# A recommendation tower on eight cores: how the 64 results of each core leave for memory

**Profile.** One profiled execution on the slowest core, in us unless ns is written; L12 is line 12 of the kernel. 1 busy time (PEld: TensorE's weight loads), 2 busy tenths in 40 slices (PEclk: granted clock), 3 DMA queues, 4 the chain that ended last, 5 costly groups with the idle time before them and its releaser, 6 DMA issues.

```text
span 147.9 us, 1435 instructions; the slowest of 8 cores (140.9 to 147.9 us)
## 1 busy us (share of the span) xinstructions
PE 125.4 (85%) x511; PEld 100.3 (68%) x511; DVE 98.2 (66%) x109; ACT 80.5 (54%) x75; POOL 8.3 (6%) x9
## 2 busy tenths in 40 slices
PE   0950699999999979999999999989969999999500
PEld 0940534787888856888888898866758888788400
DVE  1844079803699747999999849866667959780200
ACT  0030277216866689998558498527496557652000
POOL 6300026300000000000000000000000000000000
PEclk9999569888888888888888888888875688888875
DMA  4899999999999999999999999999999478000000
GB/s 86 218 231 343 343 361 344 290 303 325 322 347 363 317 333 347 338 343 333 329 280 311 344 344 297 335 356 333 348 336 325 151 237 279 17 0 0 0 0 0
DMA packets 11478, 38.86 MB, mean 263 GB/s; under 512 B 1008, under 2 KB 1712, under 8 KB 11440
## 3 DMA queue, kind: packets, MB, share of 16 engines
q1 hardware_dynamic: 10608, 36.19, 74.3%
q0 software_dynamic: 576, 2.10, 4.6%
q10 hardware_dynamic: 288, 0.49, 1.8%
HBM read 38.78 MB, written 0.00 MB: 262 GB/s over the span
## 4 chain that ended last, share of the span: by engine, by line
PE 62%; DMA 20%; ACT 5%; DVE 5%; issue 2%; ACTq 0%; POOLq 0%; DVEq 0%
PE acc L340 42%; DMA w_raw<-wo 12%; DMA e_rows<-table,mine_idx 7%; PE acc L378 6%; PE tps L355 5%; PE tps L349 4%; DVE w_lo L657 3%; ACT w_hi L489 3%; PE acc L315 2%; DMA ints_i<-ints 2%; PE acc L429 1%; PE acc L467 1%; ACT rows_b L499 1%; PE tps L363 1%; ACT rows_a L580 0%
## 5 line engine op out<-in xcount | busy, mean ns | idle before, releaser
L657 DVE TENSOR_TENSOR w_lo<-w_raw,w_hi 128x2048 fp32r<-128x2048 f32 (+1 forms) x33 | 68.2, 2094 | 13.4 <-ACT w_hi L489 13.3
L489 ACT CAST w_hi<-w_raw 128x2048 fp32r<-128x2048 f32 (+1 forms) x33 | 57.3, 1749 | 21.1 <-PE acc L340 9.3
L340 PE MATMUL acc<-w_lo,or 128*128 128x512 f32 x48 | 15.6, 435 | 0.5 <-DVE w_lo L657 0.5
L340 PE MATMUL acc<-w_hi,or 128*128 128x512 f32 x48 | 15.6, 435 | 0.0
L340 PEld LDWEIGHTS acc<-w_lo,or 128*128 128x128 f32 x48 | 10.4, 218 | 3.1 <-DVE w_lo L657 1.0
L340 PEld LDWEIGHTS acc<-w_hi,or 128*128 128x128 f32 x48 | 10.4, 218 | 2.0
L363 PE MATMUL tps<-con 128*128 128x128 f32 x50 | 8.4, 335 | 3.5 <-DMA con<-consts 3.5
L349 PE MATMUL tps<-con,e_rows 128*128 128x128 f32 x32 | 5.5, 336 | 6.8 <-DMA e_rows<-table,mine_idx 6.8
L340 PE MATMUL acc<-w_hi,hid 128*128 128x512 f32 x32 | 10.1, 442 | 0.2 <-ACT hid L529 0.2
L340 PE MATMUL acc<-w_hi,and_first 128*128 128x512 f32 x32 | 9.3, 436 | 1.1 <-ACT and_first L511 1.1
L363 PEld LDWEIGHTS tps<-con 128*128 128x128 f32 x50 | 7.7, 180 | 3.5 <-DMA con<-consts 3.5
(11 more groups left out here) (122 smaller groups left out, 157.8 us busy)
## 6 DMA issues: line engine op xcount, KB each, us to landing
w_raw<-wa SPq DMA_DIRECT2D x12, 1024.0 KB, 21.4
w_raw<-wo SPq DMA_DIRECT2D x9, 1024.0 KB, 17.2
w_raw<-wn SPq DMA_DIRECT2D x8, 1024.0 KB, 20.3
w_raw<-wo SPq DMA_DIRECT2D x6, 512.0 KB, 18.2
w_raw<-wt SPq DMA_DIRECT2D x3, 512.0 KB, 5.2
t_raw<-wt SPq DMA_DIRECT2D x1, 512.0 KB, 16.5
w_raw<-wt SPq DMA_DIRECT2D x2, 256.0 KB, 4.6
extras_raw<-extras ACTq DMA_DIRECT2D x2, 156.0 KB
```

Source lines behind the costliest of these rows:

```text
L340: ins = pe.matmul(bank_of(b), x_of(i, part), w[:, i * width + b * BANK:i * width + (b + 1) * BANK], start=False, stop=last)
L489: act.copy(hi_part(u), w_raw[:, u % RAW_RING, 0:n]).then_inc(hi_set, 1)
L657: dve.tensor_tensor(w_lo[:, u % RAW_RING, 0:n], w_raw[:, u % RAW_RING, 0:n], hi_part(u).bitcast(F32), ALU.subtract).then_inc(lo_set, 1)
```

**Timings so far.**

| what | value |
|---|---|
| median of three runs | 152.48 us (147.77 to 152.7) |
| the profiled execution's own time | 149.72 us |
| its span, slowest core (core 3) | 147.9 us |
| spans of cores 0 to 7 | 141.4, 144.0, 140.9, 147.9, 144.0, 141.3, 147.8, 141.7 us |
| mean granted TensorE clock, cores 0 to 7 | 0.809, 0.815, 0.811, 0.797, 0.816, 0.812, 0.803, 0.814 |
| PE busy | 125.4 us, 85% of the span |
| VectorE busy | 98.2 us, 66% |
| ScalarE busy | 80.5 us, 54% |
| last 40th parts of the span with an engine at work | none in the last two |

**Computes.**

```python
e = jnp.stack([tbl_0[ids[:, 0]], ..., tbl_7[ids[:, 7]]], axis=1)
z = _L0_rec_ref(e, Wn1, bn1, Wn2, bn2, Wa1, ba1, Wa2, ba2, Wo1, bo1, Wo2, bo2, not_idx, and_pairs, or_pairs)
h = jnp.concatenate([z, dense_ctx], axis=1)      # 512 x 1040
h = jnp.maximum(h @ W_top1 + b_top1, 0.0)        # 512 x 512
h = jnp.maximum(h @ W_top2 + b_top2, 0.0)        # 512 x 256
y = h @ W_top3                                   # 512 x 1
```

**Modification.** The result tile `y` grows from one to 32 columns and is zeroed at the start; the sum is written to its first column. VectorE then transposes the tile in squares of 32x32 into `y_row`, so that results 0 to 31 stand in one row of partition 0 and results 32 to 63 in one row of partition 32. SyncE stores the first row and ScalarE, on its own queue, the second, as 128 contiguous bytes each. SyncE waits for both.

```diff
--- before.py
+++ after.py
@@ -39,6 +39,7 @@
 NE = NF + 2
 D1, D2, DC = 512, 256, 16
 BANK = 512
+SQ = 32
 
 
 UNIT_KT = 2
@@ -147,7 +148,8 @@
         con = place("con", [P, C_COLS], F32)
         w3_sb = place("w3_sb", [R, D2], F32)
         y_terms = place("y_terms", [R, D2], F32)
-        y = place("y", [R, 1], F32)
+        y = place("y", [R, SQ], F32)
+        y_row = place("y_row", [R, SQ], F32)
         ints_i = place("ints_i", [P, I_COLS], I32)
         ints_f = place("ints_f", [P, I_COLS], F32)
         row_no = place("row_no", [P, NF], F32)
@@ -242,7 +244,8 @@
         h1_tp, h1_hi, h1_lo, h1_pad = sem("h1_tp"), sem("h1_hi"), sem("h1_lo"), sem("h1_pad")
         t2_done = sem("t2_done")
         y_set = sem("y_set")
-        stored = sem("stored")
+        y_summed, y_zero = sem("y_summed"), sem("y_zero")
+        stored, stored_second = sem("stored"), sem("stored_second")
 
         HI, LO = 0, 1
 
@@ -276,8 +279,9 @@
                     u, row = u + 1, row + rows
 
             sp.wait_ge(y_set, 1)
-            sp.dma_start(out, y[:]).then_inc(stored, 16)
+            sp.dma_start(out[0:SQ, :].rearrange("b o -> o b"), y_row[0:1, :]).then_inc(stored, 16)
             sp.wait_ge(stored, 16)
+            sp.wait_ge(stored_second, 16)
 
 
         @block.gpsimd
@@ -592,6 +596,8 @@
             act.wait_ge(h1_tp, 1)
             h1_hi_part = h1[:, 0:2 * D1 // P, :].rearrange("p (k j) b -> p k j b", j=2)[:, :, 0, :]
             act.activation(h1_hi_part, sums[1][:, 0:D1 // P, :], ACT.Relu).then_inc(h1_hi, 1)
+            act.wait_ge(y_set, 1)
+            act.dma_start(out[SQ:R, :].rearrange("b o -> o b"), y_row[SQ:SQ + 1, :]).then_inc(stored_second, 16)
 
 
         @block.vector
@@ -605,6 +611,7 @@
                 dve.wait_ge(prep, links[0])
 
             dve.memset(h1[:, 2 * D1 // P, :].bitcast(F32), 0.0).then_inc(h1_pad, 1)
+            dve.memset(y[:], 0.0).then_inc(y_zero, 1)
 
             field_no = con[:, C_FIELD_NO:C_FIELD_NO + NF]
             n0, n1 = not_fields[:, 0:1], not_fields[:, 1:2]
@@ -772,9 +779,12 @@
             dve.scalar_tensor_tensor(out=h1_parts[:, :, 1, :], in0=sums[1][:, 0:D1 // P, :], scalar=0.0,
                                      in1=h1_parts[:, :, 0, :].bitcast(F32), op0=ALU.max, op1=ALU.subtract).then_inc(h1_lo, 1)
             dve.wait_ge(w3_in, 16)
+            dve.wait_ge(y_zero, 1)
             dve.wait_ge(t2_done, 1)
             dve.scalar_tensor_tensor(out=y_terms[:], in0=acc[1][0:R, BANK:BANK + D2], scalar=0.0, in1=w3_sb[:],
-                                     op0=ALU.max, op1=ALU.mult, accum_out=y[:]).then_inc(y_set, 1)
+                                     op0=ALU.max, op1=ALU.mult, accum_out=y[:, 0:1]).then_inc(y_summed, 1)
+            dve.wait_ge(y_summed, 1)
+            dve.transpose(y_row[:], y[:]).then_inc(y_set, 1)
 
 
 def kernel(**inputs):
```

**Forecast.** The prediction took the serial final store to bound each core's end: net 4.4 to 5.1 us saved. Taking 4.7 us off 147.77 and 152.7 us gave 143.1 and 148.0 us; forecast 145.5 us, range 142.0 to 149.0 us.

**Effect.** The edit saved 4.0% of the run time.

The changed kernel takes 142.6 us (median of four runs, 141.75 to 142.93), against 150.82 us for the kernel before in the same comparison (147.77 to 152.7). The ratio, which compares only the undisturbed runs (147.77 and 149.17 us before, all four after), is 0.9596, 95% interval 0.9485 to 0.9707: some 6 us, and faster. The two medians are 8.2 us apart.

What follows compares the result with a forecast made beforehand.

Steps and rivals of the forecast that it cites:

- The end is serial, and the store's landing is paid in full: End of every core's span: nothing else runs after the last sum; the store takes 6.3, 12.0, slowest core 7.7 us.
- The excess lies with 64 separate writes into neighbouring addresses: Final store: its excess over a 2.3 us load comes from 64 4-byte writes; removing it saves 4.7 to 5.4 us.
- Two new stores would take 2.3 to 3 us, priced by a small load: Final store as one write on each of two queues: 2.3 to 3 us, taken from a load of 8.5 KB.
- The transpose and its hand-over would cost 0.3 us: Between last sum and store: a 64x32 transpose under 0.42 us, with the hand-over some 0.3 us added.
- The spread between cores would shrink: Ends of the cores' spans: core 6, whose store landed in 12.0 us, gains more than the slowest core's 4.4 to 5.1 us.
- The same 4.7 us taken off both ends of the earlier times: Whole kernel: 147.77 and 152.7 us less 4.7 us give 143.1 and 148.0 us; forecast 145.5 us.
- The way to the other side, any write at the end being slow: Final store: each 128-byte store again takes 6 to 7 us, time about 150.5 us; chance of within 2% 0.14.
- The second queue: Final store: one write for each of two queues, issued side by side, 2.3 to 3 us for them together.

Runs made afterwards that it cites:

- the run with ten transfers: The changed kernel with ten more transfers behind its end, each waited for before the next, mostly small pieces to scratch memory; 190.5 us in one execution.

**Why the prediction was right, and which of its terms were off.**

The main cause of the result: at the end of each core nothing runs but the store of 64 results, and as 64 writes of 4 bytes to adjacent addresses of memory it took 6.3 to 12.0 us to land, and on the slowest core 8.1 us from its issue to the end; as two runs of 128 bytes it takes 1.6 us from the issue to the end. The kernel went from 150.82 to 142.6 us, ratio 0.9596 (0.9485 to 0.9707). With the store alone put back the ratio was 1.011; with the 64 pieces kept and only their addresses put 2048 bytes apart, in scratch memory, it was 0.9611.

- **The end is serial, and the store's landing is paid in full: right.** The tail from the last sum to the end of the span was 8.55 us on the slowest core before and is 2.3 us on the slowest core now. The sum itself started on average at 135.3 us before and 136.1 us now, so nothing was won ahead of it on average; the slowest core's own sum started 1.8 us earlier (137.59 against 139.35 us), for which the change gives no reason.
- **The excess lies with 64 separate writes into neighbouring addresses: right, and both halves of the phrase were needed.** 64 pieces from one partition took 7.8 us and more, the same pieces within SBUF 1.7 us, 64 rows of 128 bytes 1.7 us, and 64 pieces of 4 bytes 1.6 us at 16 bytes apart or more, where no neighbour held them up.
- **Two new stores would take 2.3 to 3 us, priced by a small load: too high.** That was a price from issue to landing; on this measure they take about 1.0 us (0.32 us of issue and 0.7 us of wait), and 1.6 us to the end of the span. So the tail became 6.25 us shorter, not 4.4 to 5.1 us. The load was the nearest row, but in the runs the load of 64 pieces took 2.2 us where a store of 64 pieces far apart took 1.6 to 1.7 us. The Trainium skill, page DMA: Bandwidth & Descriptors, section Anatomy of one DMA, gives about 2.0 us as the fixed part of a DMA on GpSimd's path, most of it the wait for the write's receipt; here, from SyncE and ScalarE, issue and wait together are about 1.0 us, about half of that.
- **The transpose and its hand-over would cost 0.3 us: right.** They cost 0.24 us.
- **The spread between cores would shrink: right.** It was 7.0 us in the profile before (140.9 to 147.9) and is 2.7 us in the one after (137.2 to 139.9), and 2.7 to 5.3 us in its four runs. In 20 runs of the kernel before, made beside the experiments, it was 2.2 to 10.2 us.
- **The same 4.7 us taken off both ends of the earlier times, 147.77 and 152.7 us, with 145.5 us as the middle: this step failed in size.** The time came out 2.9 us under the forecast, though within 142.0 to 149.0 us. One part of that is the price of the new stores. The other is the long landings: 12.0 us on one core had been counted as a gain of that core alone, and not as what sets the time of other runs. They are a second cost of the same pieces: with the store put back they were 10.9 to 11.3 us on three cores, each ending 6.5 to 7.1 us after its neighbour's. In 11 of the 20 runs of the kernel before one or two cores took 149.0 to 152.1 us, while the median core took 143.2 to 144.9 us; in the nine others the slowest core took 144.5 to 147.2 us. These runs have no trace, so that long landings are behind them is a reading. A core with such a landing gets back about 10 us, not 5. As the time is that of the slowest of eight cores, the top of the range fell further than its bottom: from 147.77 to 152.7 us before, to 141.75 to 142.93 us now.
- **The way to the other side, any write at the end being slow: it did not happen.** Both 128-byte stores together cost 1.6 us to the end of the span.
- **The second queue** was not given a price of its own. With both 128-byte stores on one queue the kernel took 143.11 us (ratio to before 0.9675), and the trace shows 0.3 us; with 32 pieces on each of two queues it took as long as before (ratio 1.005). Of the two parts of the change, the long runs are worth nearly all; the ratio alone, 0.008 above the changed kernel's with both intervals overlapping, wouldn't exclude 1 us for the second queue.

Open: what in the memory or the DMA engines makes near pieces slow. The runs give the boundary (8 against 16 bytes) and the price (0.11 us for each near piece beyond 16), but not which part does it. That the long landings come from the neighbour is likely, not shown. In three traces with near pieces at the end (the kernel before, the store put back, two queues with 32 pieces each) all twelve pairs of neighbours overlapped by their own times. In six of them the later core's landing was long, 10.9 to 13.5 us; in five it was not, among them cores 4 and 5 in all three traces, and nothing in the runs says why. The reading rests on the end times of the long ones and on far pieces that took 7 us only beside the neighbour's near ones; a run in which one core of each pair stores nothing was not made.

**What to carry to other kernels.**

When the last DMA of a kernel takes several us for a few hundred bytes, look at how its pieces lie in memory before looking at queues: results that stand one to a partition are worth a 0.2 us transpose into rows. 64 such small adjacent writes are harmful in the middle of a program too: there they held up the weights by some 5 us. And a long landing on one core of eight is not noise to be averaged away, since the slowest core sets the time.

**What the hardware showed that I had not expected.**

- The landing of near pieces seems to depend on the other core of the pair (cores 0 and 1, 2 and 3, and so on): 6.3 to 7.2 us alone, 10 to 13.5 us where the other core's had started first, though not in every case. A store of far pieces, 1.6 to 1.7 us by itself, took 7.0 to 8.2 us on the four cores whose neighbour was storing near pieces.
- 64 pieces of 4 bytes take 1.6 us from one issue to the next if they are 16 bytes apart, and 16 pieces without a gap take 1.3 us. Two runs of 128 bytes on two queues take 1.3 us by the same measure (136.35 to 137.61 us on core 6 of the run with ten transfers): the small pieces are nearly as quick once they are apart.
- 64 near pieces put behind the weights in the same queue cut the rate to 97 GB/s in one slice of 3.6 us; one run of 256 bytes in their place left it above 280 GB/s there.
- The kernel before took no longer at a granted clock of 0.80 to 0.82 than at 0.90 to 0.97: its cores took 140.9 to 147.9 us in its profile at the lower, and 140.6 to 152.1 us in the 20 runs at the higher. That the stream of weights, near 330 GB/s, sets its pace fits this and is borne out by one run: where 64 near pieces held up the stream by an estimated 4.9 us, the last sum started 4.6 us later in the mean (141.1 us, against 136.5 us with one run of 256 bytes in their place).
